# Mixture-of-experts layer: the order of intermediate and token rows in an expert tile, three homes for token rows, and pieces read two tiles behind their load

## The chip, the cores and the metric

The kernel runs on one core of one Trainium2 chip. Times are device microseconds (us); the median of several runs counts. Engines: TensorE (PE, matmuls), VectorE (DVE), ScalarE (ACT), GpSimd (POOL) and SyncE (SP, which here only issues transfers). Each has its own queue and works through it in order; semaphores join them.

## What is computed

4096 tokens of 512 values go through a layer with 8 routed experts (two for each token) and one shared expert, and the input is added. All in fp32:

```
scores = softmax((x @ wt.T + cond @ wg.T) / 2);  w, e = top_k(scores, 2);  w = w / sum(w)
routed = sum over k of w[k] * ((leaky(x @ w_gate[e]) * (x @ w_up[e])) @ w_down[e])     # 512 -> 256 -> 512
shared = (leaky(x @ sw_gate) * (x @ sw_up)) @ sw_down                                  # 512 -> 512 -> 512
out = x + routed + shared
```

## The kernel before

fp32 accuracy is had from fp16 pairs: each operand is scaled and split into a high part (ScalarE) and a low part (VectorE), and three products (high x high, high x low, low x high) are summed in fp32. "Split" below means these two steps.

The work has four stages. First the router: logits, top two, and the position of each token in a list sorted by expert, padded to 71 tiles of 128 rows (`TILES`), each tile of one expert. Second, three of eight groups of 512 tokens go through the shared expert (`EARLY = 3`), so that TensorE has work while the weights of all experts are loaded, measured and split. The weights come in chunks, `gu(e)` (gate and up of an expert, 1 MB) and `dn(e)` (down, 0.5 MB). The lists `MEASURE_*`, `HIGH_*` and `LOW_*` say by hand behind which of the twelve blocks `s` (four to a group) a chunk is measured, its high part or its low part made; `BEHIND_SPLIT` says which earlier chunk must be split before its place in memory is loaded again. A block is `gate_up` (24 matmuls), ScalarE's `shared_gate`, two products and a low part on VectorE (`shared_h`); `down(g)` follows each group, four slices `m` of 12 matmuls, and `rows_out(g)` copies its result to `acc` on ScalarE. The slot map (`slot_map`, 64 small matmuls into bank 4) finds the token of each slot; `token_slots` reads it, and the gathers need it. `tile_hots` and `tile_scales` make the scale of each tile on VectorE.

Third come the 71 expert tiles. Tile i: GpSimd gathers 128 token rows from memory (L468), ScalarE and VectorE split them (`x_high_e` L621, `x_low_e` L936), SP issues a transposing transfer (`turn_x`, L381), and TensorE multiplies with gate and up (L1171, 12 matmuls). ScalarE scales the gate half (`gate_out` L661), VectorE makes the intermediate (L984, L988), it is measured (`h_square` L665) and split (`h_high_e` L671, L1005), transposed by SP (`turn_h`, L386), and TensorE multiplies it with down three tiles later (L1185). ScalarE copies the result out (`y_rows` L677) and SP stores it to `slot_rows` (`store_y` L374). The code of turn i is written out by hand on every engine. The order on ScalarE is: `gate_out(i)`, token rows of i+3, `h_square(i)`, `y_rows(i-3)`, `h_high_e(i)`. On VectorE: intermediate of i, token rows of i+3, scales and low part of i. On SP: store of i-3, transpose of the tokens of i+3, transpose of the intermediate of i. Split token rows have two homes (`xrow`), gathered rows two (`xg`), transposed ones four (`xts`: two in `xb`, two in `htx`). In turns 4 to 11 the fourth group's xT comes in four pieces into one buffer (`x_piece`): loaded at the end of an even turn, split in the next.

Fourth, the other five groups go through the shared expert, and VectorE adds, for every token, its two rows of `slot_rows` (gathered by GpSimd) with their weights, the shared part and x. For the first three groups x is added to `acc` beforehand by twelve accumulating transfers from GpSimd's queue (`add_x`, L462), eight of them before the slot map is waited for, four in the first expert turns.

SP's turn, which the change reorders, as it is before:

```
store_y(i - AHEAD, (b - AHEAD) % U)
turn_x(i + AHEAD, (b + AHEAD) % U, static and i + AHEAD < U)
turn_h(i, b)
if static and U <= i < U + 2 * KH and i % 2 == 0:
    load_piece((i - U) // 2)
```

## Time and profile before

| | |
|---|---|
| median of 3 runs | 636.19 us (634.27 to 636.88) |
| the profiled execution | 636.72 us, span 634.9 us |
| TensorE busy | 586.1 us, 92% of the span; mean granted clock 0.978 |
| VectorE, ScalarE, GpSimd busy | 407.9 (64%), 322.3 (51%), 182.1 us (29%) |
| transfers | 143.68 MB, mean 226 GB/s |
| stages | router to 41 us, three shared groups to 162 us, expert tiles to about 471 us, five shared groups to the end |

Busy time is that of the instructions of an engine; the span is from the first to the last of one execution. "Idle before" is the time in which an engine did nothing ahead of an instruction, with the engine or transfer that ended it. In the windows, the granted clock is TensorE's, 1.00 being full speed, and the DMA share is the mean busy share of 16 DMA engines; where transfers of several queues overlap it may go above 1.

### The profile page before, as it was taken

To read this page: it belongs to the slowest core of one execution; us is meant where nothing else is said; L and a number is where in the kernel's file an instruction comes from. 1 tells how busy PE (TensorE), PEld (TensorE's weight loads), DVE (VectorE), ACT (ScalarE), POOL (GpSimd) and SP (SyncE) were. 2 spreads that over 40 slices of the span, in tenths; PEclk is the share of its full clock that TensorE was granted. 3 is DMA by queue.
4 is the path that set the end of the run, shared out by engine and by line. 5 is a ranking of instruction groups with operands and counts; after the bars stand their busy time and mean duration, and the time that the engine had idled before them with its cause. 6 is when DMAs were issued, how large, how long until landed. Compare 5 with 4: busy or idle time off the path is not lost.

```text
span 634.9 us, 9965 instructions
## 1 busy us (share of the span) xinstructions
PE 586.1 (92%) x2594; PEld 288.1 (45%) x2594; DVE 407.9 (64%) x895; ACT 322.3 (51%) x603; POOL 182.1 (29%) x259
## 2 busy tenths in 40 slices
PE   6999997599789779999999998999999999999997
PEld 1234635366334324444444443444444646464745
DVE  2688679638765465666666665666534868687745
ACT  3638985516455466666666665666542222222220
POOL 0000011203622122223322232222006756565500
PEclk9999999869789999999999999999999999999999
DMA  8959788864789779998999999999938696969541
GB/s 296 401 199 371 239 297 239 267 164 165 140 206 211 191 200 209 248 228 220 250 213 251 231 227 201 230 205 226 213 97 295 203 325 192 316 192 313 161 153 66
DMA packets 175563, 143.68 MB, mean 226 GB/s; under 512 B 119776, under 2 KB 136160, under 8 KB 175520
## 3 DMA queue, kind: packets, MB, share of 16 engines
q1 hardware_dynamic: 162992, 104.60, 61.9%
q0 software_dynamic: 12528, 38.54, 23.3%
q8 instruction: 22, 0.36, 0.2%
q14 instruction: 21, 0.17, 0.1%
HBM read 88.19 MB, written 27.00 MB: 181 GB/s over the span
## 4 chain that ended last, share of the span: by engine, by line
PE 41%; DMA 21%; DVE 18%; ACT 9%; issue 5%; SPq 5%; DVEq 0%; POOL 0%; ACTq 0%; POOLq 0%
PE bank L1171 18%; PE bank L1109 8%; PE bank L1185 7%; DMA xb<-xb 5%; DMA htx<-xb 5%; PE bank L1126 4%; DVE wexp L757 3%; DMA htx<-in_xT 2%; PE bank L1088 2%; DMA wexp<-in_xT 2%; ACT wexp L552 2%; DMA area<-in_x 2%; DVE gs_t L924 2%; DVE gs_t L922 2%; DMA out_dram<-area 1%
## 5 line engine op out<-in xcount | busy, mean ns | idle before, releaser
L1171 PE MATMUL bank<-wexp,xb 128*128 x432 | 101.5, 386 | 13.8 <-DMA xb<-xb 9.5
L1171 PE MATMUL bank<-wexp,htx 128*128 x420 | 98.0, 384 | 11.2 <-DMA htx<-xb 11.2
L1109 PE MATMUL bank<-htx,swgu 128*128 128x512 f16 x480 | 104.6, 379 | 0.0
L1185 PE MATMUL bank<-wexp,area 128*128 x426 | 103.2, 379 | 0.0
L468 POOL DMA_INDIRECT area<-in_x,idx_e x71 | 73.7, 1038 | 37.3 <-issue 31.6
L1171 PEld LDWEIGHTS bank<-wexp,xb 128*128 128x128 f16 x432 | 41.9, 99 | 69.4 <-issue 22.9
L508 POOL DMA_INDIRECT wexp<-slot_rows,idx_c x64 | 68.2, 1066 | 16.1 <-issue 13.7
L1109 PEld LDWEIGHTS bank<-htx,swgu 128*128 128x128 f16 x480 | 46.6, 98 | 56.8 <-DVE htx L804 0.5
L465 POOL COPY idx_e<-slot_tok 128x1 int32 (+1 forms) x71 | 15.3, 216 | 193.4 <-DVE xb L936 176.0
L1171 PEld LDWEIGHTS bank<-wexp,htx 128*128 128x128 f16 x420 | 40.5, 99 | 64.8 <-issue 19.3
L1109 PE MATMUL bank<-xb,swgu 128*128 128x512 f16 x288 | 65.4, 387 | 1.5 <-DVE gs_t L924 1.1
L936 DVE SCALAR_TENSOR_TENSOR xb<-area,scale,xb 128x512 f16<-128x512 f32 x71 | 52.9, 746 | 20.5 <-ACT xb L621 20.3
L621 ACT ACTIVATE xb<-area,scale 128x512 f16<-128x512 f32 x71 | 50.7, 716 | 28.4 <-DMA xb<-xb 11.8
L1185 PEld LDWEIGHTS bank<-wexp,area 128*128 128x128 f16 x426 | 41.7, 98 | 50.3
L984 DVE SCALAR_TENSOR_TENSOR gs_t<-gs_t 128x256 f32<-128x256 f32 x71 | 30.1, 424 | 45.9 <-ACT gs_t L661 45.9
L1126 PE MATMUL bank<-swd,ht_late 128*128 128x512 f32 x240 | 56.9, 395 | 1.8 <-DVE ht_late L928 1.8
L611 ACT ACTIVATE gs_t<-bank,inv_sh 128x512 f32<-128x512 f32 x32 | 21.9, 684 | 70.0 <-PE bank L1109 70.0
L661 ACT ACTIVATE gs_t<-bank,inv_gu 128x256 f32<-128x256 f32 x71 | 33.5, 472 | 46.6 <-PE bank L1171 46.5
L1005 DVE SCALAR_TENSOR_TENSOR gs_t<-htx,h_scale,gs_t 128x256 f16<-128x256 f32 x71 | 34.4, 485 | 30.3 <-ACT gs_t L671 30.3
L1126 PEld LDWEIGHTS bank<-swd,ht_late 128*128 128x128 f32 x240 | 44.9, 188 | 12.4 <-DVE ht_late L928 2.6
L677 ACT ACTIVATE area<-bank,y_scale 128x512 f32<-128x512 f32 x71 | 47.5, 669 | 1.1 <-PE bank L1185 1.1
L922 DVE SCALAR_TENSOR_TENSOR gs_t<-gs_t 128x512 f32<-128x512 f32 x32 | 22.0, 688 | 36.4 <-ACT gs_t L611 36.4
(154 smaller groups left out, 673.8 us busy)
## 6 DMA issues: line engine op xcount, KB each, us to landing
slot_rows<-area SPq DMA_DIRECT2D x71, 256.0 KB, 2.8
htx<-in_xT SPq DMA_DIRECT2D x6, 1024.0 KB, 7.6
area<-in_w_down SPq DMA_DIRECT2D x10, 512.0 KB, 6.0
area<-in_x SPq DMA_DIRECT2D x20, 256.0 KB, 5.6
out_dram<-area SPq DMA_DIRECT2D x20, 256.0 KB, 4.7
wexp<-in_w_gate SPq DMA_DIRECT2D x9, 512.0 KB, 5.5
wexp<-in_w_up SPq DMA_DIRECT2D x9, 512.0 KB, 7.4
wexp<-in_xT SPq DMA_DIRECT2D x4, 1024.0 KB, 13.7
```

The lines of the kernel that those rows point to most:

```text
L468: nc.gpsimd.indirect_dma_start(out=xg[:, b % 2, :], out_offset=None, in_=x, in_offset=bass.IndirectOffsetOnAxis(ap=idx_e[:, b:b + 1], axis ...
L508: nc.gpsimd.indirect_dma_start(out=yg[:, b, k, :], out_offset=None, in_=slot_rows, in_offset=bass.IndirectOffsetOnAxis(ap=idx_c[:, n:n + 1 ...
L621: A(xrow[:, b % 2, 0, :], xg[:, b % 2, :], C, scale=scale[:, X:X + 1]).then_inc(exhi_ok, 1)
L661: A(ge[:, b % 2, :], ps_gu[b][:, 0:M], C, scale=inv_gu[:, bass.ds(i, 1)]).then_inc(eg_ok, 1)
L677: A(ysb[:, b, :], ps_y[b][:, :], C, scale=y_scale[:, b:b + 1]).then_inc(ey_ok, 1)
L922: V.scalar_tensor_tensor(g, g, SLOPE, g, ALU.mult, ALU.max).then_inc(lg_ok, 1)
L936: V.scalar_tensor_tensor(xrow[:, b % 2, 1, :], xg[:, b % 2, :], scale[:, X:X + 1], xrow[:, b % 2, 0, :], ALU.mult, ALU.subtract).then_inc( ...
L1005: V.scalar_tensor_tensor(hrow[:, b % 2, 1, :], h, h_scale[:, c], hrow[:, b % 2, 0, :], ALU.mult, ALU.subtract).then_inc(ehlo_ok, 1)
L1109: last = mm(ps[b][:, :], swgu[:, which, wp, k, m * P:(m + 1) * P], xhl[:, xp, k, :], start=n == 0, stop=n == 3 * KH - 1)
L1126: last = mm(ps_p[t][:, :], ht[:, hp, m, t * P:(t + 1) * P], swd[:, wp, m, :], start=m == 0 and n == 0, stop=m == KS - 1 and n == 2)
L1171: last = mm(ps_gu[b][:, :], xts[b][:, xp * KH + k, :], w, start=n == 0, stop=n == 3 * KH - 1)
L1185: last = mm(ps_y[b][:, :], hts[:, b, hp * KM + m, :], w, start=n == 0, stop=n == 3 * KM - 1)
```

## The change

In an expert turn the intermediate goes first on all three engines. ScalarE: `gate_out(i)`, `h_square(i)`, `y_rows(i-3)`, `h_high_e(i)`, then token rows, now those of i+4. VectorE: all of the intermediate of i, then token rows of i+4. SP: transpose of the intermediate of i, transpose of the tokens of i+4, store of i-3, then at most one load. Token rows, gathered rows and output rows have three homes each (output rows had four); tiles 0 to 3 are split and transposed before turn 0.

Each third turn from 1 on loads 128 rows into `x_piece`: six pieces of expert 7's weights (turns 1 to 16, no longer loaded and split behind the third group), four of xT (19 to 28), and twelve blocks of x (31 to 64). Weights and xT are split two turns behind their load; blocks of x are added to `acc` by GpSimd (`tensor_tensor`) in place of the accumulating transfers, each behind a gather eight tiles on from the load's turn. The slot map gets bank 1 and moves ahead of the last slice of `down(1)`, and `token_slots`, the last chunk scales and the tables of tile scales move into VectorE's work behind the second group. TensorE waits for the pieces of expert 7 at tile 32. The loops of the last stage (on all five engines) and GpSimd's loop over the tiles are written out.

The lists, the constants and the homes:

```diff
-HIGH_DOWN = [[], [dn(2), gu(3), dn(3)], [gu(7), dn(7)]]
+HIGH_DOWN = [[], [dn(2), gu(3), dn(3)], []]
...
-LOW_DOWN = [[], [dn(1), gu(2), dn(2), gu(3)], [gu(7), dn(7)]]
+LOW_DOWN = [[], [dn(1), gu(2), dn(2), gu(3)], []]
...
+        X_AHEAD = U
+        R = 3
+        LAST_AT, LOAD_STEP, SPLIT_LAG, ADD_LAG = 1, 3, 2, 8
+        X_AT = LAST_AT + LOAD_STEP * PIECES
+        ROWS_AT = X_AT + LOAD_STEP * KH
...
-        xrow = xb[:, 0:1024].bitcast(F16).rearrange("p (b s h) -> p b s h", b=2, s=2)
+        xrow3 = sb("xrow3", [P, H])
+        xrow = [home.bitcast(F16).rearrange("p (s h) -> p s h", s=2)
+                for home in (xb[:, 0:512], xb[:, 512:1024], xrow3[:, :])]
...
-        xg = area1[:, 0:1024].rearrange("p (b h) -> p b h", b=2)
+        xg = [area1[:, 0:512], area1[:, 512:1024], area2[:, 1536:2048]]
-        ysb = area2[:, :].rearrange("p (b h) -> p b h", b=U)
+        ysb = area2[:, 0:R * H].rearrange("p (b h) -> p b h", b=R)
```

SyncE:

```diff
-            for n in range(gu(2), CHUNKS):
+            for n in range(gu(2), gu(LAST_E)):
                 load_chunk(n)
...
+            def load_last(n):
+                if n:
+                    sp.wait_ge(last_lo_ok, n)
+                if n < KH:
+                    sp.dma_start(x_piece[:, 0:M], w_gate[LAST_E, n * P:(n + 1) * P, :]).then_inc(last_in, 16)
+                    sp.dma_start(x_piece[:, M:2 * M], w_up[LAST_E, n * P:(n + 1) * P, :]).then_inc(last_in, 16)
+                else:
+                    sp.dma_start(x_piece, w_down[LAST_E, (n - KH) * P:(n - KH + 1) * P, :]).then_inc(last_in, 16)
+            def load_row(t):
+                if t:
+                    sp.wait_ge(x_added, t)
+                else:
+                    sp.wait_ge(xlo_ok, EARLY * KH + KH)
+                    sp.wait_ge(p_ok, EARLY * TPG)
+                sp.dma_start(x_piece, x[t * P:(t + 1) * P, :]).then_inc(xr_in, 16)
...
+                    turn_h(i, b)
+                    if i + X_AHEAD < TILES:
+                        turn_x(i + X_AHEAD, b, False)
                     if not (static and i < AHEAD):
-                        store_y(i - AHEAD, (b - AHEAD) % U)
-                    if not last:
-                        turn_x(i + AHEAD, (b + AHEAD) % U, static and i + AHEAD < U)
-                    turn_h(i, b)
-                    if static and U <= i < U + 2 * KH and i % 2 == 0:
-                        load_piece((i - U) // 2)
+                        store_y(i - AHEAD)
+                    if i in range(LAST_AT, X_AT, LOAD_STEP):
+                        load_last((i - LAST_AT) // LOAD_STEP)
+                    if i in range(X_AT, ROWS_AT, LOAD_STEP):
+                        load_piece((i - X_AT) // LOAD_STEP)
+                    if i in range(ROWS_AT, ROWS_AT + LOAD_STEP * EARLY * TPG, LOAD_STEP):
+                        load_row((i - ROWS_AT) // LOAD_STEP)
```

GpSimd:

```diff
             def add_x(t):
-                pool.wait_ge(p_ok, t + 1)
-                nc.gpsimd.dma_start(acc[:, t, :], x[t * P:(t + 1) * P, :], accum_op=ALU.add).then_inc(x_added, 16)
+                pool.wait_ge(xr_in, 16 * (t + 1))
+                nc.gpsimd.tensor_tensor(acc[:, t, :], acc[:, t, :], x_piece, ALU.add).then_inc(x_added, 1)
...
             def turn_x(i, b):
-                pool.wait_ge(exlo_ok, i - 1)
+                pool.wait_ge(exlo_ok, i + 1 - R)
...
+            for i in range(U, TILES - 1):
+                turn_x(i, i % U)
+                if i in range(ROWS_AT + ADD_LAG, TILES - 1, LOAD_STEP):
+                    add_x((i - ROWS_AT - ADD_LAG) // LOAD_STEP)
```

ScalarE:

```diff
-                    act.wait_ge(lo_ok, split_count(gu(7)))
+                    act.wait_ge(lo_ok, split_count(gu(5)))
...
                     gate_out(i, b, first=static and i < 2)
-                    if not last:
-                        x_high_e(i + AHEAD, (b + AHEAD) % U, j * 32 + 16 * ((b + AHEAD) // 2 + 1),
-                                 j * 16 + 16 * ((b + AHEAD - 2) // U + 1))
                     h_square(i, b)
-...
+                    if i >= AHEAD:
+                        y_rows(i - AHEAD)
...
+                    if i + X_AHEAD < TILES:
+                        x_high_e(i + X_AHEAD)
+                    loaded = i - SPLIT_LAG
+                    if loaded in range(LAST_AT, X_AT, LOAD_STEP):
+                        n = (loaded - LAST_AT) // LOAD_STEP
+                        act.wait_ge(last_in, 16 * (n + 1 + min(n + 1, KH)))
+                        A(last_part(n, 0), x_piece, C, scale=last_scale(n)).then_inc(last_hi_ok, 1)
+                    if loaded in range(X_AT, ROWS_AT, LOAD_STEP):
+                        k = (loaded - X_AT) // LOAD_STEP
```

VectorE:

```diff
-                    if s == 2 * KS + 1:
-                        token_slots()
-                        chunk_scales(FIRST_SUM, CHUNKS, 4)
...
                 for n in LOW_DOWN[g]:
                     chunk_low(n)
-            tile_hots()
-            tile_scales(1)
-            tile_scales(0)
+                    if n == dn(1):
+                        token_slots()
+                        chunk_scales(FIRST_SUM, CHUNKS, 4)
+                if g == 1:
+                    tile_hots()
+                    tile_scales(1)
+                    tile_scales(0)
```

TensorE:

```diff
                 for m in range(KS):
-                    if m == 0 and early(g) and g == 2:
-                        pe.wait_ge(map_ok, 1)
+                    if m == KS - 1 and early(g) and g == 1:
+                        slot_map()
                     pe.wait_ge(hlo_ok, g * KS + (m + 1))
...
-                pe.wait_ge(p_ok, 2 * TPG)
+                pe.wait_ge(h_ok, 2 * KS)
...
-                    if s == 2 * KS:
-                        slot_map()
+                    if s == 2 * KS + 1:
+                        pe.wait_ge(map_ok, 1)
...
+                if i == T // P:
+                    pe.wait_ge(last_lo_ok, PIECES)
...
-            pe.wait_ge(lo_ok, CHUNKS)
+            pe.wait_ge(lo_ok, gu(LAST_E))
```

## Rows read from the trace of the kernel before

**Rows 1.** Page, part 1: busy time, share of the span and instructions of each engine.

```profile
PE 586.1 (92%) x2594; PEld 288.1 (45%) x2594; DVE 407.9 (64%) x895; ACT 322.3 (51%) x603; POOL 182.1 (29%) x259
```

**Rows 2.** Waits of TensorE: for whom, us in total, times, longest.

```profile
PE bank L1171 <- DMA htx<-xb: 11.2, 10, 2.7
PE bank L1171 <- DMA xb<-xb: 9.5, 9, 2.2
PE bank L1139 <- ACT acc L578: 6.9, 1, 6.9
...
PE bank L1171 <- issue: 4.1, 1, 4.1
```

**Rows 3.** TensorE in time: start, us, line, count, idle before [releaser].

```profile
108.31 4.28 PE L1126 MATMUL bank<-swd,ht_early 128*128 128x512 f32 x12 [3.19 <-DVE ht_early L928]
...
125.08 8.81 PE L1139 MATMUL bank<-wexp 128*128 128x71 f16 x64 [6.93 <-ACT acc L578]
133.71 17.37 PE L1109 MATMUL bank<-xb,swgu 128*128 128x512 f16 x72
150.73 11.50 PE L1126 MATMUL bank<-swd,ht_early 128*128 128x512 f32 x48
166.29 7.78 PE L1171 MATMUL bank<-wexp,xb 128*128 x24 [4.06 <-issue]
176.73 7.04 PE L1171 MATMUL bank<-wexp,htx 128*128 x24 [2.66 <-DMA htx<-xb]
183.60 1.46 PE L1185 MATMUL bank<-wexp,area 128*128 x6
```

**Rows 4.** VectorE in time, same columns.

```profile
106.12 0.75 DVE L924 SCALAR_TENSOR_TENSOR gs_t<-bank,inv_sh,gs_t 128x512 f32<-128x512 f32 x1
...
120.43 2.35 DVE L757 SCALAR_TENSOR_TENSOR wexp<-area,scale,wexp 128x2048 f16<-128x2048 f32 x1 [2.60 <-ACT wexp L569]
...
156.71 0.69 DVE L928 TENSOR_TENSOR ht_early<-gs_t,ht_early 128x512 fp32r<-128x512 f32 x1 [0.70 <-ACT ht_early L615]
...
165.05 0.74 DVE L889 TENSOR_TENSOR tile_cmp<-cst,tile_f 128x568 f32<-128x568 f32 x1
```

**Rows 5.** ScalarE in time, same columns.

```profile
122.89 2.04 ACT L578 ACTIVATE acc<-bank 128x512 f32<-128x512 f32 x4
...
169.35 0.72 ACT L621 ACTIVATE xb<-area,scale 128x512 f16<-128x512 f32 x1 [3.32 <-DVE inv_gu L901]
```

**Rows 6.** Windows: length, PE, PEld, DVE, ACT, POOL busy, PE clock, DMA share, GB/s.

```profile
125.00:134.00 9.00, 8.92 (x65) 8.79 (x66) 5.59 (x5) 3.98 (x4) 2.29 (x3) 0.50 1.03 249
165.00:180.00 15.00, 11.05 (x35) 4.19 (x36) 9.85 (x24) 5.85 (x14) 7.89 (x12) 0.73 0.95 185
200.00:240.00 40.00, 30.80 (x138) 12.70 (x137) 22.34 (x71) 22.68 (x55) 9.41 (x17) 1.00 0.80 196
280.00:320.00 40.00, 40.00 (x187) 18.16 (x186) 26.06 (x84) 27.14 (x64) 11.66 (x21) 1.00 0.96 242
```

**Rows 7.** Chain that ended last, in time: start, us, what.

```profile
194.07 3.23 DMA htx<-in_xT
...
272.90 6.74 DMA xb<-xb
...
283.83 2.59 PE bank L1171 x12
...
384.66 8.54 DMA xb<-xb
```

**Rows 8.** TensorE in the expert tiles, columns as in rows 3.

```profile
279.77 2.76 PE L1171 MATMUL bank<-wexp,xb 128*128 x12 [0.96 <-DMA xb<-xb]
```

**Rows 9.** SyncE's queue in the same turn, columns as in rows 3.

```profile
272.46 0.33 SPq L374 DMA_DIRECT2D slot_rows<-area  x1
...
274.33 1.38 SPq L386 DMA_TRANSPOSE area<-gs_t  x1
```

**Rows 10.** Page, part 5: one group of GpSimd, busy us, mean ns, idle before.

```profile
L468 POOL DMA_INDIRECT area<-in_x,idx_e x71 | 73.7, 1038 | 37.3 <-issue 31.6
```

150 lines of the change are left out of this document (79 added, 71 removed).

## The prediction

> **What bounds the kernel now.** The page's first line has TensorE busy for 92% of the span [rows 1], so I read TensorE first: its waits, then its instructions in order of time at each wait, then for each wait the instructions of the engine named as releaser. The reader is to see in the list of waits [rows 2] that 20.7 us go to the two transposed token buffers (11.2 and 9.5), 6.9 us to ScalarE's copy of shared rows, and 4.1 us to "issue". In order of time they lie in three places: around the slot map (3.19 us, then 6.93 us), at the step from the shared blocks to the expert tiles (4.06 and 2.66 us), and in the expert tiles from 183.60 us on (20.7 less 2.66, so 18.0 us) [rows 2, 3]. In the expert tiles without a wait TensorE is busy for all 40.00 of 40 us [rows 6]; there the floor is the matmul work: 12 gate/up matmuls in 2.59 us [rows 7] and 6 down matmuls in half of that, 3.88 us a tile, 275 us for 71 tiles. After the last tile TensorE is the bound again, and nothing of that stage is moved but its loops being written out.
>
> **Part 1, the slot map.** Before, the map runs after the first gate/up block of the third shared group, because its bank 4 is free only when ScalarE has copied the second group's rows out; these copies start at 122.89 us [rows 5], behind a late weight load. TensorE stands idle for 6.93 us, and then the map takes 8.81 us at a granted clock of 0.50, that is at the 1.2 GHz level [rows 3, 6]. After, the map has bank 1 and stands ahead of the last slice of the second group's down product, where TensorE waited 3.19 us for VectorE anyway [rows 3]. It can start when the product of block 7 is done, 106.12 + 0.75 = 106.9 us [rows 4]. At its old length it ends at 115.7; the slice that follows takes 2.9 us (a quarter of the 11.50 us of 48 matmuls), to 118.6; four gate/up blocks at 5.4 us (between 5.2 at full clock and the 5.8 us that the row of 72 matmuls in 17.37 us gives) end at 140.2; the down product of 11.5 us ends at 151.7, against 150.73 + 11.50 = 162.2 before. That is 10.5 us less. Against it stands VectorE: the tables of tile scales, from 165.05 to the 169.35 at which ScalarE is released by them, 4.3 us [rows 4, 5], now lie behind the split of gate/up chunk 3, which is done at 120.43 + 2.35 = 122.8 and can't be earlier, as its weights come late. So the product of block 8 comes at 127.1 + 1.4 = 128.5 instead of 127.0. Three blocks of VectorE work follow, each with its shared split and its chunk splits (2.35 and 1.28 us in the profile), and I get the last low part at about 149.8 and the last slice 3 us behind it: 153. **Saved: 9.2 us.** The bounds are 5 (map on TensorE late, VectorE the bound in all blocks) and 13 us (the map at half its length if the clock is granted at its 2.4 GHz level, with the tables hidden). What ScalarE does less here, two chunk copies, was in front of the token rows: it only helps.
>
> **Part 2, the step into the expert tiles.** Before, from 162.2 to the first down product at 183.60 it is 21.4 us: 4.06 wait (the last chunk's low part on VectorE ends at 165.05, where the tables begin), 7.78 and 7.04 us for four gate/up blocks, half of it at a clock mean of 0.73, and 2.66 us for the third tile's transpose, issued only after the tables [rows 3 to 6]. After, expert 7's two chunks aren't split here, the tables are long done, four tiles are transposed ahead. The first transpose can be issued 2.1 us after the last low part of the shared block (one chunk split and one token split, 1.28 + 0.75) and lands some 4 to 5.5 us later, while the last slice takes 3: I take 3 us of wait (1.2 to 4.6). The third waits for the last slice and needs 2.2 us of ScalarE and VectorE first, then 5.5 to land: at +7.7, just when two blocks have run. Four blocks take 10.4 us at full clock, 14.8 as now; a wait stands ahead of them as before, so I take 11.4. Sum 14.4. **Saved: 7.0 us** (2 to 10).
>
> **Part 3, the expert tiles.** Of the 18.0 us of waits, 9.2 lie between 200 and 240 us (30.80 busy of 40) [rows 6]. There ScalarE and VectorE stop in mid-tile for a piece of xT that SP issued in that same turn: the chain has its load of 3.23 us [rows 7] with ScalarE and VectorE behind it, and behind these the next intermediate. With the split two turns (7.8 us) behind the load this wait is covered twice over. The rest, 8.8 us, are single late transposes. Before, the turn of SP is: store, transpose of tile i+3, transpose of the intermediate. The transpose issued at 272.90 behind the store of 272.46 landed after 6.74 us, and TensorE, ready at 279.77 - 0.96 = 278.8, waited [rows 7 to 9]. So it had 5.9 us. After, the intermediate goes first (its low part could be ready at about 273.4, since ScalarE and VectorE put no token row ahead of it), the token transpose for i+4 follows at 274.7, and it is needed at 278.8 + 3.88 = 282.7: 8.0 us, 2.1 more. The worst row of the chain is 8.54 [rows 7]; most others lie below 7. A third home also breaks the ring in which ScalarE waited for a transpose to free a row: three tiles round, not two. SP's own queue pays for order: two issues of 1.3 and 1.2 us, a store of 0.33, gaps of 0.1, some 3.1 us in 3.88 [rows 9], and each third turn a load of 0.6: still under the tile. Added are 18 loads net (6 pieces of expert 7, 12 token rows; the four of xT were there), 18 splits of which only 6 are new on ScalarE and VectorE (0.7 each, once in three tiles, beside 26 of 40 us busy [rows 6]), and 12 additions on GpSimd; the 12 accumulating transfers go. Nothing of it is on TensorE. **Saved: 16 us**, leaving 2 (bounds: 18, and below nothing as in the first rival).
>
> The addition on GpSimd is in no row. From below: VectorE takes 0.69 us for 128x512 of fp32 [rows 4]; from above I take the 6.2 us from which it would matter (second rival), far from the row, so it costs nothing. The Trainium skill's GPSIMD Engine Reference (section 3.1, elementwise, side by side) has such an addition 1.96 times as long as VectorE's; an estimate by it is 1.35 us, and the sum stays.
>
> **The sum.** 634.9 - 9.2 - 7.0 - 16.0 = 602.7 us of span. The profiled execution took 636.7, 1.8 more than its span, and is 0.5 above the median of the runs: 602.7 + 1.8 - 0.5 = **604 us**.
>
> **Rivals.** First, the transfers become the bound of the tiles. In the stretch without waits they move 242 GB/s at a share of 0.96 [rows 6], 0.94 MB a tile; a 0.262 MB load in each third tile adds 0.087 MB. If 242 were the ceiling, a tile would take 9.3% more, 0.36 us, over 66 tiles 24 us, and the tiles' stage would be 6 us longer than now: 634.9 - 16.2 + 6 + 1.3 = 626 us. For it: the share, and single transposes of 8.54 us. Against it: the share reaches such values with overlapping queues, the shared stage has 249 GB/s at a share of 1.03 [rows 6], and TensorE isn't late at all at 0.96. The Trainium skill's DMA: Bandwidth & Descriptors (Latency and other measured facts) gives transposes 261 GB/s in a strided case; an estimate by it is that the 264 GB/s asked for just don't fit, 1% over. A half-way outcome lies at 615. Chance 0.19 for 612 to 632.
>
> Second, the slower side: GpSimd's addition holds up SP. SP may not load row t before row t-1 is added, and all transposes and stores queue behind that wait. GpSimd comes to this addition about two tiles (7.8 us) before SP wants it, and spends 1.04 us on the gather and 0.5 on its index [rows 10]. So it decides from an addition of some 6.2 us on; from there each us costs 11 us. At 9.5 us it is 36 us, and the kernel stands at 640. Nothing in the profile but the missing row speaks for it; 0.69 us for VectorE speaks against. Chance 0.04.
>
> Third, the head gains nothing net: the map in the old gap and the earlier tables make VectorE's splits the bound, and the gap before tile 0 stays at 4 us with the lower clock. Then only part 3 and some 5 us of part 1 and 2 remain: 615 us. Chance 0.09.
>
> Fourth, the steps save more, the map at the higher clock and no wait at all in the tiles: 592 to 596. Chance 0.06. The forecast itself, 594 to 612, has 0.62.
>
> The range is 592 to 621: it holds the forecast, half of the first and third rival. A measurement of this kernel tells about 0.5% (3 us) from no change. Faster by more than that: 0.93 (all but the second rival and the far tail of the first), within 0.03, slower 0.04.
>
> **What would show it.** In the profile after: the map begins near 107 us right behind the matmuls of the down product, and no wait of several us for ScalarE is left; the first gate/up matmul of the tiles lies near 156, the first down product near 167; the stage has at most a handful of waits for transposed tokens, 2 us in all, and none with a load of a piece in the chain; from the first down product to the end of the last about 3.9 us a tile. I am wrong if the waits for the transposes stay at 10 us or more with a DMA share above 1.1 (first rival), if SP waits for GpSimd (second), or if TensorE waits for VectorE's low parts between 125 and 155 us (third).

## The result, and the profile after

The changed kernel takes 620.29 us (median of 4 runs, 618.9 to 620.83), beside 636.54 us for the kernel before on the same chip (4 runs, 634.27 to 637.64): a ratio of 0.9746, 95% interval [0.9714, 0.9777]. That is 16.2 us less, where 32 were forecast. Here and below a median is of all runs of a kernel, while a ratio leaves out slow runs, those over 1.5% above the fastest of the same kernel. The profiled execution has a span of 618.6 us (before 634.9) at a mean granted clock of 0.983.

Part 1 of the page of the changed kernel, to lay beside [rows 1]: TensorE's busy time hardly moved, its idle time went from 48.8 to 36.3 us.

```profile
PE 582.3 (94%) x2594; PEld 287.9 (47%) x2594; DVE 420.7 (68%) x899; ACT 316.6 (51%) x607; POOL 200.5 (32%) x259
```

TensorE in time around the slot map and the first tiles, changed kernel (start, us, line, count, idle before), to lay beside [rows 3]. L1176 is `down`, L1189 the slot map, L1159 the shared gate/up, L1223 gate/up and L1237 down of the expert tiles:

```profile
102.52 3.04 PE L1176 MATMUL bank<-swd,ht_early 128*128 128x512 f32 x12 [0.27 <-DVE ht_early L971]
107.46 8.89 PE L1189 MATMUL bank<-wexp 128*128 128x71 f16 x64 [1.89 <-DVE gs_t L967]
116.09 4.12 PE L1176 MATMUL bank<-swd,ht_early 128*128 128x512 f32 x12
120.05 20.89 PE L1159 MATMUL bank<-xb,swgu 128*128 128x512 f16 x96
140.59 11.50 PE L1176 MATMUL bank<-swd,ht_early 128*128 128x512 f32 x48
153.61 5.57 PE L1223 MATMUL bank<-wexp,xb 128*128 x24 [1.51 <-DMA xb<-xb]
161.17 5.35 PE L1223 MATMUL bank<-wexp,htx 128*128 x24 [1.99 <-DMA htx<-xrow]
166.36 1.46 PE L1237 MATMUL bank<-wexp,area 128*128 x6
```

The 6.93 us for ScalarE's copies are gone, the third group runs without a gap, the four first gate/up blocks of the tiles wait 3.5 us in place of 6.72, and the first down product begins at 166.36 instead of 183.60 us. So 17.2 us were saved by then. From there to the end the changed kernel takes 452.2 us and the one before 451.3 (634.9 less 183.60). This sum has two parts. From the first down product to the end of the last the changed kernel takes 295.7 us (166.36 to 462.05) and the one before 292.5 (183.60 to 476.10); from there to the end, in the last shared groups, 156.6 and 158.8. **So the expert tiles, where 16 us were to be saved, gave nothing**: they took 3.2 us more. In the profiled execution of the repeat, *after_again* (span 613.3 us), they took 3.1 us less than before (289.4).

The last down product of the two kernels, before and then changed:

```profile
473.35 2.75 PE L1185 MATMUL bank<-wexp,area 128*128 x12
459.30 2.75 PE L1237 MATMUL bank<-wexp,area 128*128 x12
```

Waits of TensorE, changed kernel (us in total, times, longest), beside [rows 2]:

```profile
PE bank L1223 <- DMA xb<-xb: 9.4, 5, 3.3
PE bank L1223 <- DMA htx<-xb: 5.8, 3, 4.1
...
PE bank L1237 <- DMA area<-gs_t: 3.1, 2, 2.4
...
```

From 184 us on the waits in the tiles were 18.0 us before; now, from 166.36 on, they are 17.2 us in ten pieces. There are fewer, but they are longer, and behind the longest ones the matmuls run slower too. TensorE in the tiles:

```profile
241.17 4.45 PE L1223 MATMUL bank<-wexp,xb 128*128 x12 [3.34 <-DMA xb<-xb]
...
318.70 1.67 PE L1237 MATMUL bank<-wexp,area 128*128 x6 [2.38 <-DMA area<-gs_t]
320.98 3.87 PE L1223 MATMUL bank<-wexp,xb 128*128 x12 [0.61 <-DMA xb<-xb]
356.00 2.76 PE L1223 MATMUL bank<-wexp,xb 128*128 x12 [2.67 <-DMA xb<-xb]
...
431.71 4.45 PE L1223 MATMUL bank<-wexp,htx 128*128 x12 [4.14 <-DMA htx<-xb]
```

Behind waits of 3.34 and 4.14 us the same 12 matmuls take 4.45 us in place of 2.76, part of it at the 1.2 GHz level: the window from 240 to 280 us below has a granted clock of 0.96. Three such places cost 4.5 us (1.69 + 1.11 + 1.69) beyond the waits, more than the 0.8 us by which the waits are shorter in total; before, the waits in the tiles were of up to 2.18 us behind the first 200 us, and the 12 matmuls behind each took 2.76.

Windows of the changed kernel (length, PE, PEld, DVE, ACT, POOL busy, PE clock, DMA share, GB/s), beside [rows 6]:

```profile
200.00:240.00 40.00, 35.60 (x161) 14.85 (x159) 26.95 (x81) 26.48 (x63) 11.16 (x18) 1.00 1.11 226
240.00:280.00 40.00, 38.83 (x172) 17.12 (x173) 26.60 (x78) 24.62 (x59) 13.41 (x20) 0.96 1.15 246
280.00:320.00 40.00, 37.07 (x171) 16.28 (x169) 25.84 (x79) 24.97 (x61) 15.04 (x21) 1.00 1.07 226
```

The stretch from 200 to 240 us, in which the four xT pieces lay before, gained 4.8 us (30.80 busy before), but 280 to 320, where nothing was idle before, lost 2.9. In the chain that ended last, transposes of token rows stand with these times from issue to landing (the first row is a load of a piece, one of six there):

```profile
205.62 4.38 DMA htx<-in_w_up
...
232.20 8.84 DMA xb<-xb
...
312.57 8.28 DMA xb<-xb
...
383.47 8.83 DMA xb<-xb
...
421.25 10.33 DMA htx<-xb
```

Over the token transposes of tiles 8 to 70 the median of this time has hardly moved: by the semaphore events of the traces it is 5.1 us before and 5.0 in the changed kernel. What grew is the tail: one of 63 lay above 8 us before, eight in the changed kernel, three in *after_again*.

### The profile page after: what moved, and what is told of

Its sections match the earlier page's. It is cut to its first block, busy times and chain, and to the rows that moved or that the text cites. A ratio compares the mean times of both kernels' runs of the same rounds, so it can differ in the third digit from the quotient of the medians.

```text
span 618.6 us, 9649 instructions
## 1 busy us (share of the span) xinstructions
PE 582.3 (94%) x2594; PEld 287.9 (47%) x2594; DVE 420.7 (68%) x899; ACT 316.6 (51%) x607; POOL 200.5 (32%) x259
## 4 chain that ended last, share of the span: by engine, by line
PE 34%; DVE 20%; DMA 17%; ACT 14%; issue 8%; SPq 7%; POOL 1%; DVEq 0%; ACTq 0%; POOLq 0%
PE bank L1159 17%; PE bank L1176 9%; DMA xb<-xb 4%; PE bank L1223 4%; DVE wexp L801 3%; DVE htx L1032 3%; DVE gs_t L1028 3%; ACT area L718 2%; PE bank L1138 2%; DMA wexp<-in_xT 2%; ACT wexp L594 2%; DMA htx<-in_w_up 2%; SPq L400 2%; DMA area<-gs_t 2%; DMA area<-in_x,idx_e 2%
## 5 line engine op out<-in xcount | busy, mean ns | idle before, releaser
L1223 PE MATMUL bank<-wexp,xb 128*128 x432 | 102.0, 387 | 10.0 <-DMA xb<-xb 9.4
L1237 PE MATMUL bank<-wexp,area 128*128 x426 | 103.4, 380 | 3.2 <-DMA area<-gs_t 3.1
L1223 PE MATMUL bank<-wexp,htx 128*128 x420 | 97.9, 384 | 7.9 <-DMA htx<-xb 5.8
L1159 PE MATMUL bank<-htx,swgu 128*128 128x512 f16 x480 | 104.6, 379 | 0.0
L510 POOL COPY idx_e<-slot_tok 128x1 int32<-128x1 int32 x71 | 24.7, 347 | 182.1 <-DVE xb L979 82.2
L705 ACT ACTIVATE gs_t<-htx 128x256 f32<-128x256 f32 x71 | 29.6, 416 | 95.5 <-DVE htx L1032 91.8
L514 POOL DMA_INDIRECT area<-in_x,idx_e x71 | 71.6, 1009 | 11.4 <-POOL idx_e L510 9.3
L1159 PEld LDWEIGHTS bank<-htx,swgu 128*128 128x128 f16 x480 | 46.6, 98 | 56.8 <-issue 1.0
L1223 PEld LDWEIGHTS bank<-wexp,xb 128*128 128x128 f16 x432 | 42.1, 99 | 65.4 <-issue 18.8
L1223 PEld LDWEIGHTS bank<-wexp,htx 128*128 128x128 f16 x420 | 40.8, 99 | 60.2 <-issue 13.3
L1237 PEld LDWEIGHTS bank<-wexp,area 128*128 128x128 f16 x426 | 41.3, 98 | 54.9 <-issue 6.0
L1159 PE MATMUL bank<-xb,swgu 128*128 128x512 f16 x288 | 63.2, 379 | 1.5 <-DVE gs_t L967 1.1
L1176 PE MATMUL bank<-swd,ht_late 128*128 128x512 f32 x240 | 56.4, 394 | 0.0
L1176 PEld LDWEIGHTS bank<-swd,ht_late 128*128 128x128 f32 x240 | 45.0, 188 | 10.0 <-DVE ht_late L971 0.2
L1159 PEld LDWEIGHTS bank<-xb,swgu 128*128 128x128 f16 x288 | 27.6, 98 | 35.8 <-DVE gs_t L967 2.1
L979 DVE SCALAR_TENSOR_TENSOR xb<-area,scale,xb 128x512 f16<-128x512 f32 x48 | 36.9, 771 | 6.7 <-ACT xb L661 4.2
L1028 DVE SCALAR_TENSOR_TENSOR gs_t<-gs_t 128x256 f32<-128x256 f32 x71 | 34.6, 488 | 9.4 <-ACT gs_t L701 9.0
```

The source lines that it names most:

```text
L510: nc.gpsimd.tensor_copy(idx_e[:, b:b + 1], slot_tok[:, bass.ds(i, 1)]).then_inc(eidx_ok, 1)
L514: nc.gpsimd.indirect_dma_start(out=xg[i % R], out_offset=None, in_=x, in_offset=bass.IndirectOffsetOnAxis(ap=idx_e[:, b:b + 1], axis=0)).t ...
L705: A(ge[:, b % 2, :], he[:, b % 2, :], ACT.Square, accum_out=h_sq[:, b:b + 1]).then_inc(hsq_ok, 1)
L979: V.scalar_tensor_tensor(xrow[i % R][:, 1, :], xg[i % R], scale[:, X:X + 1], xrow[i % R][:, 0, :], ALU.mult, ALU.subtract).then_inc(exlo_o ...
L1028: V.scalar_tensor_tensor(g, g, SLOPE, g, ALU.mult, ALU.max).then_inc(elg_ok, 1)
L1159: last = mm(ps[b][:, :], swgu[:, which, wp, k, m * P:(m + 1) * P], xhl[:, xp, k, :], start=n == 0, stop=n == 3 * KH - 1)
```

## The experiments

All times are medians beside runs of the kernel before on the same chip (634.4 and 634.3 us in the first two groups, 633.5 in the third, 634.6 and 635.2 in the last two). The changed kernel itself was timed again in the third group only (617.37 us); beside kernels of other groups its ratios, 0.9746 and 0.9775, are the surer comparison. In the expectations theory T is that the transfers are at their limit in the tiles. It is the prediction's first rival.

**First group: take a cost away.** *small_loads*: of 22 loads into `x_piece` all but the first move 16 rows, so their values are missing.

```diff
-                sp.dma_start(x_piece, x[t * P:(t + 1) * P, :]).then_inc(xr_in, 16)
+                sp.dma_start(x_piece[0:16, :], x[0:16, :]).then_inc(xr_in, 16)
...
-                sp.dma_start(x_piece, xT_v[:, k, EARLY * GT:(EARLY + 1) * GT]).then_inc(xp_in, 16)
+                sp.dma_start(x_piece[0:16, :], xT_v[0:16, k, EARLY * GT:(EARLY + 1) * GT]).then_inc(xp_in, 16)
```

> The changed kernel, but of the 22 loads of 256 KB in the expert tiles only the first is whole; the others move 16 of 128 rows (the output is left wrong in what they feed). Theory T (the transfers bound the tiles: the change gave the engines lead, but put 18 loads more into a stage whose transfers have no room): the waits of TensorE in the tiles fall from 17 us to about 7, time 609 to 612 us. Theory Q (the order: a token transpose now stands behind an intermediate's and is as late as before, whatever the load): nothing changes, 618 to 621 us. Theory G (GpSimd's additions hold VectorE up): nothing changes, 618 to 621 us.

616.38 us (608.43 to 622.11), ratio 0.9679 [0.9586, 0.9773]. The median lies between what theory T and the other two ask for, some 1 to 4 us below the changed kernel, and the interval holds the changed kernel's 0.9746: this run doesn't tell them apart. TensorE's waits in the tiles, from 184 us on, are 14.1 us in its profiled execution, where T asked for 7.

*small_gather*: from tile 4 on the gather is 16 plain rows.

```diff
+                if i >= U:
+                    nc.gpsimd.dma_start(xg[i % R][0:16, :], x[0:16, :]).then_inc(xg_in[i % R], 16)
+                    return
```

> The changed kernel, but the gather of each tile from 4 on is a plain transfer of 16 rows from the same queue (leaves out 7/8 of the gathered bytes; the output is left wrong). Theory T: 0.23 of 0.94 MB a tile goes, the waits for transposes vanish, 603 to 606 us. Theory Q: 616 to 620 us. Theory G: 618 to 621 us.

602.88 us (600.41 to 605.6), ratio 0.9520 [0.9444, 0.9596]: 14 to 17 us less than the changed kernel. A window of 60 us of small_gather:

```profile
180.00:240.00 60.00, 59.62 (x275) 26.26 (x274) 42.17 (x127) 40.03 (x96) 12.29 (x30) 1.00 0.86 195
```

With light transfers the changed order leaves next to no wait: the token transposes land after a median of 3.1 us, the longest of 63 after 5.2. It doesn't show whether the bytes or the indexed form of the gather are what slows them, since both are gone here; pool_plain below parts the two.

*small_add*: GpSimd adds one column, so x is missing from the rest of the first groups.

```diff
-                nc.gpsimd.tensor_tensor(acc[:, t, :], acc[:, t, :], x_piece, ALU.add).then_inc(x_added, 1)
+                nc.gpsimd.tensor_tensor(acc[:, t, 0:1], acc[:, t, 0:1], x_piece[:, 0:1], ALU.add).then_inc(x_added, 1)
```

> The changed kernel, but GpSimd adds only one column of each block of x (leaves out the rest of x for the first 1536 tokens). Theory T: no change, 618 to 621 us. Theory Q: no change. Theory G: the additions of some 1.4 us no longer hold VectorE, the waits go, 606 to 612 us.

615.89 us (608.81 to 619.88), ratio 0.963 [0.9538, 0.9721], waits in the tiles still 16.3 us. Its median lies between the theories and its interval just below the changed kernel's 0.9746, so a few us may be in it. It shortens only the addition; GpSimd still waits for each block, and the first addition is still preceded by 7.7 us of idle time. What that costs is said with the second rival below.

*rows_dma*: the twelve accumulating transfers are back, at their old places; no blocks of x through `x_piece`.

```diff
-                pool.wait_ge(xr_in, 16 * (t + 1))
-                nc.gpsimd.tensor_tensor(acc[:, t, :], acc[:, t, :], x_piece, ALU.add).then_inc(x_added, 1)
+                pool.wait_ge(p_ok, t + 1)
+                nc.gpsimd.dma_start(acc[:, t, :], x[t * P:(t + 1) * P, :], accum_op=ALU.add).then_inc(x_added, 16)
```

> The changed kernel with one part undone: x is added to acc by twelve accumulating transfers as before, eight ahead of the slot map's result and four in the first expert turns; turns 31 to 64 then have no load. Theory T: the waits in turns 31 to 67 shrink by about half of their 11 us, 612 to 616 us, and the kernel beats the changed one. Theory Q: no change there, 618 to 621 us. Theory G: 610 to 614 us, and small_add shows the same.

623.29 us (619.18 to 627.26), ratio 0.9841 [0.9751, 0.9931]: a miss. Its last four accumulating transfers are issued between 153.4 and 158.7 us, beside the first transposes; TensorE in rows_dma:

```profile
173.54 4.06 PE L1222 MATMUL bank<-wexp,htx 128*128 x12 [9.85 <-DMA htx<-xb]
```

Its first down product so comes at 177.44, 11.1 us later than in the changed kernel. From there to the end of the last one it takes 285.2 us, against 295.7 and 289.4 in the two profiled executions of the changed kernel: the blocks of x in the tiles cost some 4 to 10 us there, and theory T is right for that stage. The additions on GpSimd pay as a whole, because they keep traffic away from the head.

**Second group: which transfer, which order.** *pool_plain*: from tile 7 on a plain 256 KB from the same queue in place of the indexed gather, so the wrong tokens. *sp_plain*: the same bytes from SyncE's queue, behind the token transpose of its turn and ahead of the store.

```diff
+                if i >= 7:
+                    nc.gpsimd.dma_start(xg[i % R], x[i % NC * P:(i % NC + 1) * P, :]).then_inc(xg_in[i % R], 16)
+                    return
```

```diff
+                    if i + 7 < TILES:
+                        n = i + 7
+                        sp.dma_start(xg[n % R], x[n % NC * P:(n % NC + 1) * P, :]).then_inc(xh_in[n % R], 16)
```

> The changed kernel, but from tile 7 on GpSimd's queue moves 128 consecutive rows of x by a plain transfer in place of the indexed gather: same bytes, same queue, same time (the tokens are the wrong ones from there on). Theory C (packets of GpSimd's queue in flight beside transposes slow both, whatever they carry): as the changed kernel, 614 to 622 us. Theory B (the bytes of the token rows are too many): the same, 614 to 622 us. Theory I (the indexed gather itself is slow, its rows lying anywhere): the waits go, 602 to 608 us.

> The same bytes again, but from tile 7 on by a plain transfer from SP's own queue, behind the token transpose of each turn, so that it is not in flight beside the transposes of another queue (wrong tokens again). Theory C: the waits go though no byte is saved, 602 to 609 us. Theory B: 614 to 622 us. Theory I: 602 to 608 us, as the plain transfer on GpSimd's queue.

pool_plain 609.37 us (607.25 to 612.79), ratio 0.9643 [0.9557, 0.973]; sp_plain 622.55 us (619.42 to 624.22), ratio 0.9822 [0.9735, 0.9909]. pool_plain lies between what theory I and the other two ask for. The indexed form costs some 7 to 8 us over a plain one with the same bytes (the intervals just touch), and the token transposes land after a median of 4.4 us, the longest after 7.3. The other half of small_gather's gain then comes with the bytes. One queue for all is no help: the waits move to the intermediates (13.8 us, 15 times), which none of the three theories had.

*old_sp*: SyncE's order of before (store, tokens, intermediate), everything else as changed.

```diff
-                    turn_h(i, b)
-                    if i + X_AHEAD < TILES:
-                        turn_x(i + X_AHEAD, b, False)
                     if not (static and i < AHEAD):
                         store_y(i - AHEAD)
+                    if i + X_AHEAD < TILES:
+                        turn_x(i + X_AHEAD, b, False)
+                    turn_h(i, b)
```

> The changed kernel with SP's order of before: store, token transpose, transpose of the intermediate (the token rows still four tiles ahead, three homes). If the order on SP is what gives the lead: waits for the token transposes grow from 17 us to 22 or more, 622 to 628 us. Theories C and B (the transfers are the limit, lead doesn't matter): 617 to 623 us, no difference.

630.78 us (629.53 to 637.71, 10 runs), ratio 0.9981 [0.9941, 1.0021]. Waits of TensorE in old_sp:

```profile
PE bank L1237 <- DMA area<-gs_t: 20.4, 19, 3.5
```

The time is above the range of both theories, and the waits are not for token transposes, as expected, but for intermediates. With token rows last on ScalarE and VectorE, a SyncE that wants them first holds the intermediate back: its transpose is issued 7.1 us behind `gate_out` (median of turns 8 to 65), against 4.1 in the changed kernel.

*before_lag*: the kernel before, with each xT piece split two turns behind its load.

```diff
-                    if static and U <= i < U + 2 * KH and i % 2 == 0:
-                        load_piece((i - U) // 2)
+                    if static and i in range(U, U + 3 * KH, 3):
+                        load_piece((i - U) // 3)
```

> The kernel before with one part of the change: the four pieces of xT are loaded in each third turn from 4 on and split two turns behind their load. My prediction took 9.2 us of waits between 200 and 240 us to go with this: 625 to 628 us. Theories C and B: TensorE then runs faster into the same limit of the transfers, part of it comes back as waits for single transposes, 629 to 634 us.

629.99 us (623.89 to 641.11, 10 runs), ratio 0.9912 [0.9869, 0.9954]: 5.6 us, by the ratio, where 9.2 were booked for the pieces; the time lies in the range of theories C and B. TensorE is busy for 55.48 of 60 us from 180 to 240 there (50.80 before), and single transposes fill part of what was freed.

**Third group: the stores, and the head by itself.** *after_again* is the changed kernel once more. *store_act*: ScalarE issues the stores, behind `h_high_e`, in place of SyncE. *mix_store*: that, and eight of the twelve blocks of x by accumulating transfers ahead of the slot map. *before_map*: the kernel before, with slot map, `token_slots` and tables at their new places, nothing else. The edit of store_act, and that of before_map (its lines on VectorE are those of the change):

```diff
-                    if not (static and i < AHEAD):
-                        store_y(i - AHEAD)
...
+            def store_y(i):
+                act.wait_ge(ey_ok, i + 1)
+                act.dma_start(slot_rows[i * P:(i + 1) * P, :], ysb[:, i % R, :]).then_inc(y_out[i % R], 16)
...
+                    if i >= AHEAD:
+                        store_y(i - AHEAD)
```

```diff
-                    if m == 0 and early(g) and g == 2:
-                        pe.wait_ge(map_ok, 1)
+                    if m == KS - 1 and early(g) and g == 1:
+                        slot_map()
...
-                    if s == 2 * KS:
-                        slot_map()
```

> The changed kernel itself, timed beside the three others of this set. All theories: 616 to 621 us, waits of TensorE in the tiles of 15 to 20 us in some ten pieces, of which those above 2 us are followed by a few matmuls at the lower clock.

> The changed kernel, but ScalarE issues the stores of the output rows (behind h_high_e), not SP. Theory T2 (all 16 transfer engines are at their limit, so what counts is bytes and how long each packet holds them): no change, within 3 us of the changed kernel. Theory S (SP's one queue is the limit: two transposes, a store and a load are issued in 3.2 to 3.7 of 3.9 us, and each waits for its turn behind the other): SP gets 0.6 us a tile back and the transposes stand no longer behind the store, 604 to 612 us.

> An attempt at a better version: the changed kernel with the stores on ScalarE, the first eight blocks of x added by accumulating transfers ahead of the slot map's result (a stretch in which the transfer engines are half idle), and only the last four loaded in the tile turns. Theory T2: eight loads fewer in the tiles, 614 to 617 us. Theory S: 602 to 610 us.

> The kernel before with the head of the change only: the slot map in bank 1 ahead of the last slice of the second down product, the tables of tile scales behind the second group's splits. Expert 7's weights, the tile turns and the rows of x stay as before. By my prediction's part 1 it saves 9 us, and the token rows of tiles 2 and 3 no longer wait for the tables (2 us more): 623 to 627 us. If the time comes back in the tiles because the transfers are the limit there: 628 to 633 us.

after_again 617.37 us (615.14 to 619.78, 6 runs), ratio 0.9775 [0.9727, 0.9823]. store_act 626.78 (623.35 to 637.6, 12 runs), ratio 0.9901 [0.9863, 0.9939]: 8 to 9 us more than after_again, though SyncE's turn is shorter; mix_store 622.8 (616.57 to 628.81), ratio 0.9847 [0.9811, 0.9883]. Both are above what either of their theories asked for. A short queue of SyncE was no cure. before_map 628.45 (623.39 to 631.88), ratio 0.9924 [0.9885, 0.9964]: 5 us. TensorE in before_map:

```profile
107.32 8.88 PE L1139 MATMUL bank<-wexp 128*128 128x71 f16 x64 [1.88 <-DVE gs_t L923]
...
160.29 7.90 PE L1171 MATMUL bank<-wexp,xb 128*128 x24 [5.75 <-issue]
...
178.27 1.46 PE L1185 MATMUL bank<-wexp,area 128*128 x6
```

The map and the tables alone bring the first down product forward by 5.3 us (183.60 to 178.27). The other 11.9 of the 17.2 us come with expert 7's chunks leaving the place behind the third group and with four tiles transposed ahead.

**Fourth group: the order itself.** The changed order against the lead that goes with it. *gather_ey* delays the gather by half a turn. *rows_mid* puts token rows back in mid-turn on ScalarE and VectorE, SyncE as changed. *all_old* has the order of before on all three engines, and keeps the rest of the change: token rows four tiles ahead, three homes, loads two turns ahead of their use, the head.

```diff
+                if i >= 9:
+                    pool.wait_ge(ey_ok, i - 9 + 1)
```

```diff
+                    if i + X_AHEAD < TILES:
+                        x_high_e(i + X_AHEAD)
                     h_square(i, b)
...
-                    if i + X_AHEAD < TILES:
-                        x_high_e(i + X_AHEAD)
```

> The changed kernel, in which GpSimd's gather of token rows of tile i waits in addition until TensorE has done the down product of tile i-9, which puts it about half a turn (1.5 to 2 us) later, between two pairs of transposes and not beside one. Theory T (the transfers are at their limit as a whole, whoever stands beside whom): no change, 616 to 621 us, waits for the transposes in the tiles still 14 to 20 us. Theory R (the gather hurts the transposes because it is issued in the same us as they are): 606 to 612 us and waits below 9 us.

> The changed kernel, in which ScalarE and VectorE split the token rows in the middle of the turn, where they stood before the change (still those of tile i+4, three homes); SyncE keeps its new order, intermediate first. The low part of the intermediate comes some 0.7 us later, that of the token rows, and so the gather, some 1 to 1.5 us earlier. Theory O (intermediates first is what counts): 622 to 630 us, with waits for area<-gs_t of 10 us or more. Theory T (the transfers are at their limit, order only moves the wait): 616 to 621 us. Theory R (phase of the gather against the transposes): 606 to 614 us.

> The changed kernel with the order of before on all three engines (token rows in mid-turn, SyncE: store, token rows, intermediate), but with three homes, token rows four tiles ahead, the loads on and two turns behind, and the whole head as changed. Theory O: the order alone is worth as much as SyncE's order was, 628 to 634 us with waits of 15 us or more for area<-gs_t. Theory T: 616 to 622 us. If below 616 the new order costs time by itself and the lead does the work.

The lines of rows_mid are ScalarE's; VectorE's move likewise.

gather_ey 616.79 us (614.7 to 618.93), ratio 0.9723 [0.9689, 0.9757]: no change in time. The later gather does shorten the token transposes, to a median of 4.1 us with none above 7.6, and TensorE's waits for them fall to 2.9 us; but its waits for intermediates rise to 9.3 us (11 times; 3.1 and 6.7 us in the changed kernel and its repeat). So theory R has the effect right and the gain wrong. rows_mid 620.4 us (614.21 to 622.39), ratio 0.9757 [0.9715, 0.98]: with SyncE's order left as changed, tokens ready early still go behind the intermediate, nothing is won, and 12.1 us of the waits are for intermediates. **all_old 611.3 us (602.45 to 615.58), ratio 0.9558 [0.9503, 0.9613]**: below what either theory asked for. The new order costs time. The four combinations are now known: SyncE and the other two engines in the new order 617 to 620 us, SyncE alone in the old order 630.8, the other two alone 620.4, all three in the old order 606 to 611 (with the repeat below). No engine's order is good or bad by itself; what counts is the pair.

**Fifth group.** *all_old_again* repeats it; *xh_store* is all_old with the store behind both transposes; *old_ey* gives it gather_ey's later gather.

```diff
-                    if not (static and i < AHEAD):
-                        store_y(i - AHEAD)
                     if i + X_AHEAD < TILES:
                         turn_x(i + X_AHEAD, b, False)
                     turn_h(i, b)
+                    if not (static and i < AHEAD):
+                        store_y(i - AHEAD)
```

> The kernel of all_old once more (order of before on all three engines, everything else as changed), because its six runs lay between 602 and 616 us. If the new order costs time, the median is again 608 to 613 us; if that was chance, it is 616 to 620 us, as the changed kernel's.

> all_old with SyncE's store put last: tokens, intermediate, store; token rows in mid-turn on ScalarE and VectorE. The transposes are then issued about 0.6 us earlier in a turn, both ahead of the store. If the store in front costs the transposes their time in the queue: 605 to 609 us. If what counts is only that tokens are issued ahead of the intermediate: 609 to 613 us, as all_old. If the store between a pair's end and the next pair's start is what hurts (the changed order has it there): 616 to 620 us.

> all_old with the gather of tile i waiting for the down product of tile i-9 in addition, so that it is issued later in the turn, behind the token transpose. If the gather's phase matters in this order: 603 to 608 us (or, if it was well placed, 616 and more). If it matters as little as in the changed order (616.8 beside 617.4): 609 to 613 us.

all_old_again 606.21 us (602.27 to 611.47), ratio 0.9532 [0.9478, 0.9586]; xh_store 608.52 us (603.68 to 612.74), ratio 0.9605 [0.9553, 0.9658]; old_ey 618.53 us (612.57 to 623.68), ratio 0.9708 [0.9633, 0.9783]. The repeat holds, the store's place makes no difference that these runs can tell, and both are faster than the changed kernel. Windows of xh_store, whose profiled execution is at the fast end of its runs (span 601.9 us):

```profile
200.00:240.00 40.00, 40.00 (x187) 18.05 (x186) 28.20 (x86) 28.45 (x65) 11.72 (x21) 1.00 1.15 269
240.00:280.00 40.00, 40.00 (x187) 18.16 (x186) 29.09 (x89) 29.01 (x67) 11.73 (x21) 1.00 1.14 260
280.00:320.00 40.00, 40.00 (x187) 17.99 (x184) 26.53 (x82) 25.57 (x61) 17.06 (x24) 1.00 1.04 241
```

120 us without a wait, at up to 269 GB/s and a share of 1.15, with the same loads as in the changed kernel. Over all its tiles TensorE waits for no token transpose, and 3.6 us (4 times) for intermediates.

**Why the order costs, as read from the traces.** One undisturbed turn of three kernels: ScalarE's `gate_out`, from which all of a turn follows, and SyncE's two transposes. Before (`gate_out` L661, tokens L381, intermediate L386), then the changed kernel, then xh_store (both L701, L400, L405):

```profile
302.00 0.47 ACT L661 ACTIVATE gs_t<-bank,inv_gu 128x256 f32<-128x256 f32 x1 [0.84 <-PE bank L1171]
...
305.11 1.30 SPq L381 DMA_TRANSPOSE xb<-xb  x1
306.52 1.20 SPq L386 DMA_TRANSPOSE area<-gs_t  x1
```

```profile
279.61 0.42 ACT L705 ACTIVATE gs_t<-htx 128x256 f32<-128x256 f32 x1 [1.31 <-DVE htx L1032]
...
281.60 0.46 ACT L701 ACTIVATE gs_t<-bank,inv_gu 128x256 f32<-128x256 f32 x1
283.37 0.42 ACT L705 ACTIVATE gs_t<-htx 128x256 f32<-128x256 f32 x1 [1.31 <-DVE htx L1032]
...
285.56 1.23 SPq L405 DMA_TRANSPOSE area<-gs_t  x1
286.89 1.33 SPq L400 DMA_TRANSPOSE htx<-xb  x1
```

```profile
258.09 0.47 ACT L701 ACTIVATE gs_t<-bank,inv_gu 128x256 f32<-128x256 f32 x1 [0.84 <-PE bank L1223]
259.65 0.42 ACT L705 ACTIVATE gs_t<-htx 128x256 f32<-128x256 f32 x1 [0.48 <-DVE htx L1032]
...
260.37 1.24 SPq L400 DMA_TRANSPOSE htx<-xb  x1
261.81 1.19 SPq L405 DMA_TRANSPOSE area<-gs_t  x1
```

The intermediate's transpose is issued 4.52 us behind `gate_out` before, 3.96 in the changed kernel and 3.72 in xh_store; the tokens' 3.11, 5.29 and 2.28 us. Over turns 8 to 65 the medians are 4.8, 4.1 and 4.4 us for the intermediates and 3.1, 5.5 and 2.8 us for the tokens. So putting the intermediate first makes it hardly earlier than it is with tokens first. It is a chain that goes to and fro between ScalarE and VectorE, and ScalarE stands idle for 1.31 us in it (the row of L705) while VectorE multiplies; in xh_store the token rows stand in that gap and leave 0.48 us of idle time. Put last, they end 3.0 us later, and their gather, which is released by them, too. Of the 3.88 us that a tile more of lead gives, 2.2 are spent on being later in the turn, 1.7 stay; with the old place on ScalarE and VectorE and the store last it is 3.88 + 0.83 = 4.7. The traces bear this out: from the issue of a token transpose until TensorE has done all work ahead of its tile it is 5.8 us before, 7.4 in the changed kernel and 10.0 in xh_store (medians of tiles 8 to 70).

The gap has a second cost. In the new order ScalarE's turn is all work or gap: in the rows above it takes 3.76 us (279.61 to 283.37) beside a tile of 3.88. In the other two kernels `gate_out` stands idle for 0.84 us until TensorE is done. So in the new order ScalarE and VectorE, once late, regain 0.12 us a turn, and each split of a piece makes them later by 0.72. In the changed kernel `gate_out` is up to 4.5 us behind the end of its matmuls (tile 13), and from 184 to 450 us it waits for TensorE for 10.9 us in all; in xh_store it is at 0.04 us in most turns and waits for 35.9 us. What is late there is the issue of every transpose that follows. store_act fits this: with the issue of the store in its queue ScalarE's turn takes 3.93 us (its L701 starts at 280.27 and 284.20), more than a tile. gather_ey's ScalarE has the same 3.76 us. No run changes the length of ScalarE's turn and nothing else, so this is read from the traces, too.

## Why the prediction was right or wrong

**Bound, and part 1 and 2: right.** The map ran at 107.46 (forecast 106.9) for 8.89 us, the down product of the third group ended at 152.1 (153), the first gate/up block began at 153.61 (156), the first down product at 166.36 (167): 17.2 us saved for 16.2. The map kept its old length, as assumed; the granted clock from 105 to 125 us is 0.74. The parts can't be had one by one: with the map and the tables alone (before_map) the tiles' first wait grows to 5.75 us and 5.3 of the 9.2 us remain.

**Part 3 is the step that failed**: "Saved: 16 us, leaving 2". The tiles had 17.2 us of waits left, 0.8 less than before, and 4.5 us of slower matmuls behind three long ones came on top, so the stage took 3.2 us more (3.1 less in the repeat). The measured time is what parts 1 and 2 give alone, and that it still lies in the range of 592 to 621 us is no merit: the range was drawn that wide for the first and third rival. Three terms of part 3 were off.

First, the lead of a token transpose was put at 8.0 us, 2.1 more than before, and that was to leave at most 2 us of waits, with 8.54 us as "the worst row of the chain". In the middle the lead is 7.4 us, 1.7 more; but where it was needed it was shorter. The transposes of 232.20 and 421.25 us had 5.63 and 6.32 us until TensorE was ready (237.83 and 427.57), about the 5.9 of before, while ScalarE's `gate_out` was 3.6 and 1.3 us behind TensorE; those of 312.57 and 383.47 had 7.8 and 7.7. And the rows after have 8.28, 8.83, 8.84 and 10.33 us. The durations of before were taken as fixed, although they changed with what was in flight beside them (a median of 3.1 us in small_gather, 4.4 in pool_plain, 5.0 in the changed kernel), and the change moved all of these transfers.

Second, "its low part could be ready" earlier, because no token row is ahead of it: it is issued 0.6 us earlier in the turns shown (0.7 in the medians), since the chain had a gap just there, which I had not looked for. I read the new order as the source of the gain; with the order of before and the rest of the change the kernel takes 606 to 611 us, which is near the 604 forecast.

Third, the pieces of xT were booked at 9.2 us and are worth 5.6 (TensorE in before_map is busy for 50.84 of 60 us from 180 to 240, as the kernel before with 50.80, so it is the pieces and not the head that idle it). A likely reason, not tested by itself, is that when one cause of waits goes, a transpose a little late, hidden behind it until then, is seen.

Two more terms were put at nothing. The splits of the pieces were counted as 0.7 us of busy time beside 26 of 40 us; in a turn of ScalarE that already takes 3.76 of 3.88 us they make it late. And "two turns (7.8 us) behind the load" is 7.8 us of turns, not of cover: SyncE issues the load at the end of its turn. Loads of pieces so stand in the chain, against the forecast of none. The one of 205.62 landed at 210.00, and ScalarE, which was ready 3.8 us after the issue, waited:

```profile
210.02 0.72 ACT L738 ACTIVATE wexp<-htx,scale 128x512 f16<-128x512 f32 x1 [0.62 <-DMA htx<-in_w_up]
```

**The first rival** (transfers become the bound, 626, halfway 615, 0.19) named the right resource with a wrong mechanism. There is no ceiling of 242 GB/s: xh_store runs at 269 without a wait. Yet lighter gathers give 14 to 17 us, a plain form 7 to 8. What fits these runs is single transposes delayed by what is in flight beside them, and whether TensorE sees that depends on the lead; which transfer delays which is not shown. I asked only if the rate had a ceiling, not how far single durations spread as the share rises above 1.

**The second rival** (the addition on GpSimd) had the wrong price, but wasn't nothing. L507 of the changed kernel in the page's fifth part

```profile
L507 POOL TENSOR_TENSOR acc<-acc,htx 128x512 f32<-128x512 f32 x12 | 16.7, 1391 | 38.1 <-DMA htx<-in_x 29.9 <-issue 8.2
```

takes 1.39 us where 6.2 would matter; the estimate by the Trainium skill's GPSIMD Engine Reference (section 3.1), 1.35 us, agrees. But the row has idle time ahead of the additions too, and GpSimd issues the gathers in the same queue. 29.9 us are waits for the load of the block to land, in ten of the twelve (10.0 of it in the last, behind all gathers); 8.2 us stand ahead of the first addition without a releaser. GpSimd in the changed kernel:

```profile
295.30 0.97 POOL L514 DMA_INDIRECT area<-in_x,idx_e  x1 [0.16 <-issue]
304.42 1.26 POOL L507 TENSOR_TENSOR acc<-acc,htx 128x512 f32<-128x512 f32 x1 [8.15 <-issue]
...
306.19 1.50 POOL L514 DMA_INDIRECT area<-in_x,idx_e  x1 [0.17 <-POOL idx_e L510]
```

The next gather so comes 10.9 us behind the last one. These rows lie on the chain that ended last, and from that gather it goes on to the transpose of 312.57; TensorE's waits of 2.38 and 0.61 us and the 3.87 us for 12 matmuls come right behind. So this one stall cost some 4 us (an estimate: 2.38 + 0.61 + 1.11), and SyncE too waited for GpSimd, once, for 0.9 us. Idle time of 7.0 to 8.6 us stands ahead of the first addition in every kernel that has it, xh_store too. The additions also lengthen what VectorE does beside them, in seven of the twelve:

```profile
411.84 1.49 DVE L1028 SCALAR_TENSOR_TENSOR gs_t<-gs_t 128x256 f32<-128x256 f32 x1
```

This instruction takes 0.42 us otherwise; in small_add no instruction of VectorE in the tiles is longer than usual by more than 0.25 us. **The third rival** (head gains nothing net) is refuted by the rows above: VectorE has the tables at 122.79 us, as forecast, and TensorE has no wait between 116 and 152 us.

**What stays open.** How much of the 6 to 11 us of the order is the later place in the turn and how much the lost slack of ScalarE; why a later gather costs all_old 7 to 12 us and the changed order nothing; which transfer it is that delays a given transpose to 8 or 10 us; and what GpSimd does in the 8 us ahead of its first addition. That the order costs by lead and slack is read from the traces; the runs show only that the order costs.

## What to carry to other kernels

Before moving a step to the front of a turn, find the gaps of the chain it joins: work that sits in an idle gap of a chain that goes to and fro between two engines may cost next to nothing there (here the intermediate was issued within 0.3 us of the same time), while behind the chain its own result comes later (here 3.0 us) and the engine's turn grows (3.76 us beside a tile of 3.88): an engine busy for 65% can still have no slack. Count a chain's length with its gaps, not busy time. Test an order and the lead that comes with it apart. A transfer's duration read from a trace is that of its neighbours' traffic; where the DMA share is near 1 or above, take the spread and not the worst row, and give the lead a margin of several us. When one cause of waits is taken away, expect another to show (here 5.6 of 9.2 us were kept). An engine that issues transfers should not stand in a wait for something else ahead of them: GpSimd's additions held the gathers behind them back.
